# A twelve-layer decoder: paired score matmuls and fillers, state-space tables and scan over 128 partitions, another form of the wide attentions' first sum

### What does this kernel compute?

```python
# layer 0 cross-attention: 16 heads of 8 over 6404 keys
q, k, v = x @ Wq + bq, ctx @ Wk + bk, ctx @ Wv + bv
y = softmax(q_h @ k_h.T * scale) @ v_h          # for each head, then @ Wo + bo
# layer 1 and 2 self-attention: 16 heads of 8 over 1024 tokens (layer 1 causal)
# layer 1 and 2 cross-attention: 8 and 16 heads of 64 over 6404 keys
# layer 3 self-attention: rank 64, softmax over 1024 tokens
# layer 3 cross-attention ends in a diagonal state-space layer:
dtA = dt[:, None] * A                            # A, C: (128 channels, 64 states), complex
dC = C * (exp(dtA) - 1.0) / A
K = 2.0 * einsum('dn,dnl->dl', dC, exp(dtA[:, :, None] * arange(L))).real
y = causal_convolution(x, K) + x * D_skip        # L = 1024
```

### Which lines change?

In l0xs, l1a and l2a the scores of two tiles, an even `k` and `k + 1`, are issued one right after the other, once the waits of both are met. In l1a and l2a, `turn_sums`, `spread` and `output`, the three short steps that close a unit, each first issue 3, 2 and 2 matmuls `stream_rows` (128x128 by 128x512, f16) whose result is overwritten, and `spread` and `output` do so before they wait for VectorE. In the wide attentions the first tile that VectorE sums in a unit is written as `pr * 0.0 + pr` and not by a copy, and GpSimd's fill of the two rows of ones in `kb_ones` comes after the signal `const`, with a semaphore of its own. The state-space tables and the scan hold channels 0 to 63 on partitions 0 to 63 and channels 64 to 127 on partitions 64 to 127, and the loop of the scan is unrolled.

```diff
@@ -1015,16 +1015,15 @@
                 eng.wait_ge(made, 2)
-                eng.memset(kb_ones[64:66, :, :], 1.0).then_inc(made, 1)
+                eng.memset(ones[:, :], 1.0).then_inc(made, 1)
                 eng.wait_ge(made, 3)
-                eng.memset(ones[:, :], 1.0).then_inc(made, 1)
-                eng.wait_ge(made, 4)
                 if nk > SC:
                     eng.memset(real_row[:, :], 0.0).then_inc(made, 1)
+                    eng.wait_ge(made, 4)
+                    eng.memset(real_row[0:last_rows, :], 1.0).then_inc(made, 1)
                     eng.wait_ge(made, 5)
-                    eng.memset(real_row[0:last_rows, :], 1.0).then_inc(made, 1)
-                    eng.wait_ge(made, 6)
                 eng.sem_inc(const, 1)
+                eng.memset(kb_ones[64:66, :, :], 1.0).then_inc(ones_made, 1)
                 for k in range(n_exp):
@@ -1146,6 +1145,8 @@
                         qs, ks = slice(hf * BANK, (hf + 1) * BANK), slice(i * P, (i + 1) * P)
+                        if k == 0:
+                            eng.wait_ge(ones_made, 1)
                         if i == 0:
@@ -1438,7 +1439,7 @@
                                 eng.wait_ge(sum_ready, u - 1)
-                            eng.tensor_copy(to, pr).then_inc(vec_summed, 1)
+                            eng.scalar_tensor_tensor(to, pr, 0.0, pr, ALU.mult, ALU.add).then_inc(vec_summed, 1)
                         else:
@@ -1679,7 +1680,13 @@
                         u, i = divmod(k, NKT)
-                        scores(k)
+
+                        if k % 2 == 0:
+                            for j in range(k, min(k + 2, n_exp)):
+                                if j >= RB:
+                                    eng.wait_ge(e_ready, j - RB + 1)
+                            for j in range(k, min(k + 2, n_exp)):
+                                scores(j)
                         for lot, (a, m) in enumerate(rounds):
@@ -2090,6 +2097,7 @@
                         slot = take()
+                        stream_rows(slot[:, 0:BANK], 3)
                         for tt in range(4):
@@ -2097,8 +2105,9 @@
+                        slot = take()
+                        stream_rows(slot[:, 0:BANK], 2)
                         eng.wait_ge(rec_ready, u + 1)
-                        slot = take()
                         for tt in range(4):
@@ -2116,7 +2126,13 @@
                         i = k - start[u]
-                        scores(k)
+
+                        if k % 2 == 0:
+                            for j in (k, k + 1):
+                                if j >= RB:
+                                    eng.wait_ge(e_ready, j - RB + 1)
+                            scores(k)
+                            scores(k + 1)
@@ -2929,9 +2946,11 @@
             def _(eng):
-                eng.dma_start(prm[:, 0, :], t["l3x_logdt"].partition_broadcast(N)).then_inc(loaded, 16)
-                eng.dma_start(prm[:, 1:5, :], t["l3x_ssm"]).then_inc(loaded, 16)
-                eng.dma_start(steps[:, :], t["l3x_steps"].partition_broadcast(N)).then_inc(loaded, 16)
+                for h in range(2):
+                    rows, ds = slice(N * h, N * h + N), slice(DH * h, DH * h + DH)
+                    eng.dma_start(prm[rows, 0, :], t["l3x_logdt"][ds].partition_broadcast(N)).then_inc(loaded, 16)
+                    eng.dma_start(prm[rows, 1:5, :], t["l3x_ssm"][:, :, ds]).then_inc(loaded, 16)
+                eng.dma_start(steps[:, :], t["l3x_steps"].partition_broadcast(P)).then_inc(loaded, 16)
@@ -2958,8 +2977,8 @@
                 for i, dst in ((1, re), (2, ang)):
-                    chain.did(eng.tensor_tensor(dst[:, :, :], col[:, i, :].unsqueeze(2).to_broadcast([N, D, B]),
-                                                steps[:, :].unsqueeze(1).to_broadcast([N, D, B]), ALU.mult))
+                    chain.did(eng.tensor_tensor(dst[:, :, :], col[:, i, :].unsqueeze(2).to_broadcast([P, DH, B]),
+                                                steps[:, :].unsqueeze(1).to_broadcast([P, DH, B]), ALU.mult))
                 chain.settle()
@@ -3031,8 +3050,10 @@
                 eng.wait_ge(tables, 1)
-                for b in range(B):
-                    mm = eng.matmul(kp[:, b:b + 1], gr[:, :, b], ones[:, :], start=True, stop=True)
+                for h in range(2):
+                    rows = slice(N * h, N * h + N)
+                    for b in range(B):
+                        mm = eng.matmul(kp[rows, b:b + 1], gr[rows, :, b], ones[rows, :], start=True, stop=True)
                 mm.then_inc(products, 1)
@@ -3098,7 +3122,7 @@
                             o = (i * 2 + c) * B
-                            mm = eng.matmul(ps[0:N, s_bank(g), o:o + B], zin[:, g % 2, i, c * N:(c + 1) * N],
+                            mm = eng.matmul(ps[half(g * GD), s_bank(g), o:o + B], zin[:, g % 2, i, c * N:(c + 1) * N],
                                             xr[:, :, g * GD + i], start=True, stop=True)
@@ -3111,8 +3135,9 @@
                     o = ps[0:B, d // WD, (d % WD) * B:(d % WD) * B + NC - 1]
-                    eng.matmul(o, tab.gr[:, d, 0:B], st[:, 0, 0:NC - 1, d], start=True, stop=False)
-                    mm = eng.matmul(o, tab.gi[:, d, 0:B], st[:, 1, 0:NC - 1, d], start=False, stop=True)
+                    r = half(d)
+                    eng.matmul(o, tab.gr[r, d % DH, 0:B], st[r, 0, 0:NC - 1, d % DH], start=True, stop=False)
+                    mm = eng.matmul(o, tab.gi[r, d % DH, 0:B], st[r, 1, 0:NC - 1, d % DH], start=False, stop=True)
                     if d % WD == WD - 1:
@@ -3172,22 +3198,16 @@
                 chain.settle()
-                with eng.Fori(0, NC - 2) as j:
-                    chain.enter(j, 5)
-                    now, new = st[:, :, bass.ds(j, 1), :], st[:, :, bass.ds(j + 1, 1), :]
-                    chain.did(eng.tensor_tensor(t1[:, :, :], now.rearrange("p c o d -> p (c o) d"),
-                                                z32r.unsqueeze(1).to_broadcast([N, 2, D]), ALU.mult))
-                    chain.did(eng.tensor_tensor(t2[:, 0, :], st[:, 1, bass.ds(j, 1), :].rearrange("p o d -> p (o d)"),
-                                                neg_zi[:, :], ALU.mult))
-                    chain.did(eng.tensor_tensor(t2[:, 1, :], st[:, 0, bass.ds(j, 1), :].rearrange("p o d -> p (o d)"),
-                                                z32i, ALU.mult))
+                for j in range(NC - 2):
+                    now, new = st[:, :, j, :], st[:, :, j + 1, :]
+                    chain.did(eng.tensor_tensor(t1[:, :, :], now, z32r.unsqueeze(1).to_broadcast([P, 2, DH]), ALU.mult))
+                    chain.did(eng.tensor_tensor(t2[:, 0, :], st[:, 1, j, :], neg_zi[:, :], ALU.mult))
+                    chain.did(eng.tensor_tensor(t2[:, 1, :], st[:, 0, j, :], z32i, ALU.mult))
                     chain.settle()
...
                     chain.settle()
-                    new = new.rearrange("p c o d -> p (c o) d")
                     chain.did(eng.tensor_tensor(new, new, t1[:, :, :], ALU.add))
                     chain.settle()
-                chain.leave(NC - 2)
                 chain.settle()
@@ -3998,7 +4018,7 @@
         tab = Env()
-        tab.zr, tab.zi, tab.gr, tab.gi = (ph.sb(x, [SSM_N, D, SSM_B + 1]) for x in ("zr", "zi", "gr", "gi"))
+        tab.zr, tab.zi, tab.gr, tab.gi = (ph.sb(x, [P, D // 2, SSM_B + 1]) for x in ("zr", "zi", "gr", "gi"))
         tab.kd = ph.sb("kd", [P, SSM_B + 1])
...
         l3_film_ssm_ffn(env, t, cT, tab)

...
```

More of the change, by code:

```diff
@@ L942, in wide_attention @@
         k_here = [ph.sem(f"k_here{b}") for b in range(2)]
-        v_half = ph.sem("v_half")
+        v_half, ones_made = ph.sem("v_half"), ph.sem("ones_made")
         bias_in, const, made = ph.sem("bias_in"), ph.sem("const"), ph.sem("made")
@@ L2909, in l3_state_tables @@
 def l3_state_tables(env, t, tab):
-    nc, N, B = env.nc, SSM_N, SSM_B + 1
+    nc, N, B, DH = env.nc, SSM_N, SSM_B + 1, D // 2
     zr, zi, gr, gi = tab.zr, tab.zi, tab.gr, tab.gi
@@ L2918, in l3_state_tables @@
     with Phase(env, "l3k") as ph:
[L2919 to L2923, removed]
+        prm = ph.sb("prm", [P, 5, DH])
+        steps = ph.sb("steps", [P, B])
+        ones = ph.sb("ones", [P, 1])
+        re, ang, turns, sc = (ph.sb(x, [P, DH, B]) for x in ("re", "ang", "turns", "sc"))
+        col = ph.sb("col", [P, 8, DH])
         kp = ph.ps("kp", [P, B])
@@ L2941, in _ @@
             def _(eng):
-                eng.wait_ge(loaded, 48)
+                eng.wait_ge(loaded, 80)
                 eng.activation(prm[:, 0, :], prm[:, 0, :], ACT.Exp).then_inc(act_done, 1)
@@ L3015, in _ @@
                 chain.settle()
-                bc = lambda a: a.unsqueeze(2).to_broadcast([N, D, B])
+                bc = lambda a: a.unsqueeze(2).to_broadcast([P, DH, B])
                 tmp, tmp2 = sc[:, :, :], ang[:, :, :]
@@ L3033, in _ @@
                 eng.wait_ge(tables, 1)
-                for b in range(B):
```

(22 more changed lines are left out.)

### Where does the old version spend its time?

One profiled execution on the slowest core, in us unless ns is written; L12 is line 12 of the kernel. 1 busy time (PEld: TensorE's weight loads), 2 busy tenths in 40 slices (PEclk: granted clock), 3 DMA queues, 4 the chain that ended last, 5 costly groups with the idle time before them and its releaser, 6 DMA issues. The chain is left out here.

```text
span 8403.3 us, 109653 instructions
## 1 busy us (share of the span) xinstructions
PE 7204.2 (86%) x38716; PEld 3164.5 (38%) x38717; DVE 5415.9 (64%) x8319; ACT 3438.5 (41%) x5970; POOL 3038.3 (36%) x2426
## 2 busy tenths in 40 slices
PE   7998899999678799999697999999999955777555
PEld 6886222222243343443322433444344321223244
DVE  4554788788534467665474666666666568888753
ACT  2332467776422244444253444444444421222311
POOL 1110000000000088888002888888888840000000
PEclk8988899999796799999887999999999976888856
DMA  1000000000000111010001111111101000000000
GB/s 33 2 1 2 17 9 6 9 8 5 32 1 10 28 29 42 15 41 1 20 7 28 29 42 30 26 42 30 42 14 41 1 13 1 1 0 0 1 3 12
DMA packets 63887, 141.08 MB, mean 17 GB/s; under 512 B 17529, under 2 KB 32386, under 8 KB 58787
## 3 DMA queue, kind: packets, MB, share of 16 engines
q1 hardware_dynamic: 62978, 133.99, 6.2%
q10 hardware_dynamic: 384, 0.39, 0.0%
HBM read 77.87 MB, written 33.95 MB: 13 GB/s over the span
## 5 line engine op out<-in xcount | busy, mean ns | idle before, releaser
L1044 POOL TENSOR_TENSOR l2x_acc<-l2x_acc,l2x_PR 128x512 f32<-128x512 f32 (+1 forms) x1430 | 1826.9, 1310 | 251.5 <-ACT l2x_PR L1281 246.7
L1281 ACT ACTIVATE l2x_PR<-l2x_ring_b 128x512 f32<-128x512 f32 x1632 | 910.6, 598 | 1030.8 <-PE l2x_ring_b L1154 1022.9
L1368 DVE TENSOR_REDUCE l2x_mx<-l2x_ring_a 128x1 f32<-128x1024 f32 x768 | 907.0, 1219 | 352.7 <-PE l2x_ring_a L1113 337.5
L1740 ACT ACTIVATE l0xs_PR<-l0xs_ring_b 128x512 f32<-128x512 f32 x1632 | 883.8, 601 | 439.4 <-PE l0xs_ring_b L1655 432.7
L1772 DVE TENSOR_REDUCE l0xs_mx<-l0xs_ring_a 128x1 f32<-128x1024 f32 x768 | 904.8, 1220 | 240.6 <-PE l0xs_ring_a L1626 234.7
L1044 POOL TENSOR_TENSOR l1x_acc<-l1x_acc,l1x_PR 128x512 f32<-128x512 f32 x710 | 907.9, 1311 | 124.1 <-ACT l1x_PR L1281 122.0
L1165 PE MATMUL l2x_oacc<-l2x_PR,l2x_V 128*64 128x512 f32 x3264 | 779.4, 603 | 0.0
L1281 ACT ACTIVATE l1x_PR<-l1x_ring_b 128x512 f32<-128x512 f32 x816 | 453.5, 598 | 540.0 <-PE l1x_ring_b L1154 535.9
L1154 PE MATMUL l2x_ring_b<-l2x_qb,l2x_kb_ones 66*128 66x512 f16 x1632 | 621.8, 381 | 0.0
L1153 PE MATMUL l2x_ring_b<-l2x_qa,l2x_ka 128*128 128x512 f16 x1632 | 620.8, 380 | 0.4 <-ACT l2x_PR L1281 0.4
L2440 POOL COPY l0f_w_s<-l0f_w_all 128x768 f32 x17 | 14.0, 822 | 1633.1 <-DMA l0f_w_all<-in_l0f_w 1390.8
(11 more groups left out here) (809 smaller groups left out, 11943.4 us busy)
## 6 DMA issues: line engine op xcount, KB each, us to landing
l2x_ka<-l2x_k_parts SPq DMA_DIRECT2D x28, 816.0 KB
l2x_k_parts<-l2x_stage SPq DMA_DIRECT2D x84, 256.0 KB
l2x_kb_ones<-l2x_k_parts SPq DMA_DIRECT2D x14, 816.0 KB
l1x_ka<-l1x_k_parts SPq DMA_DIRECT2D x12, 816.0 KB
l1x_k_parts<-l1x_stage SPq DMA_DIRECT2D x36, 256.0 KB
l0f_w_all<-in_l0f_w SPq DMA_DIRECT2D x1, 6528.0 KB, 18.2
l1x_kb_ones<-l1x_k_parts SPq DMA_DIRECT2D x6, 816.0 KB
l1x_ka<-l1x_stage SPq DMA_DIRECT2D x24, 128.0 KB
```

Source lines behind the costliest of these rows:

```text
L1044: eng.tensor_tensor(to, to, pr, ALU.add).then_inc(summed, 1)
L1281: eng.activation(PR[:, k % NP_, :], ring_b[:, k % RB, :], ACT.Exp, scale=scale).then_inc(e_ready, 1)
L1368: eng.tensor_reduce(m[:, tt, c:c + 1], slot[:, :], AX.X, ALU.max).then_inc(a_free, 1)
L1740: eng.activation(PR[:, k % NP_, :], ring_b[:, k % RB, :], ACT.Exp, scale=scale).then_inc(e_ready, 1)
```

### How long did it take before?

| | |
|---|---|
| median of 3 runs | 8346.72 us |
| profiled execution | 8405.07 us, span 8403.3 us |
| TensorE busy | 7204.2 us (86%), mean granted clock 0.892 of full |
| VectorE busy | 5415.9 us (64%) |
| ScalarE busy | 3438.5 us (41%) |
| GpSimd busy | 3038.3 us (36%) |
| l1a, from to | 2541 to 2845 us |
| l2a | 4174 to 4490 us |
| l0xs | 926 to 2202 us |
| l1x | 2853 to 3975 us |
| l2x | 4496 to 6700 us |
| l3k | 7920 to 8030 us |

### What was expected?

Two stages were taken as bound by VectorE chains, four others by TensorE with the engines feeding it back. Terms of 43 + 32 + 28 + 40 + 20 = 163 us less, taken as 155, gave 8192 us, range 8120 to 8265.

### What happened to the run time?

The edit saved 1.0% of the run time.

The kernel takes 8271.78 us (median of 6 runs, 8258.23 to 8305.17) against 8351.76 us before (median of 6, 8334.8 to 8384.1): a ratio of 0.990 with an interval of 0.9876 to 0.9924, about 80 us less. 8192 us were forecast, with a range of 8120 to 8265. The direction held; the gain is half of the forecast one.

What follows compares the result with a forecast made beforehand.

Steps and rivals of the forecast that it cites:

- the state-space layer: Tables and scan, taken as VectorE chains: half the elements a partition, 43 us and 32 us less.
- 43 us for the tables: State-space tables: with 128 partitions each VectorE pass has half the elements, 43 us less of a 110 us stage.
- 32 us for the scan: Scan, thirty iterations: half the elements and no loop gap take each from 2.57 to 1.5 us, 32 us less.
- The first sum: Last units of l1x and l2x: replacing the 17.2 us copy saves 14 us each, 28 less.
- should not be held: Last unit of l1x: VectorE's adds beside the same GpSimd stream take 1.65 us, so the new form shouldn't wait.
- The adds that I took as proof: VectorE's adds beside the same GpSimd stream in l1x, 1.65 us each, from which the new form was judged free.
- Scores in pairs in the first cross-attention: l0xs: adjacent 26-row matmuls run together in 0.39 us; every eighth tile of 1632 gains 0.2 us, 40 less.
- VectorE's feedback would cap the gain: First cross-attention: VectorE, 77% busy, limits what the pairs of scores gain; no separate size given.
- The feared fall of the granted clock: First cross-attention: packed pairs idle TensorE, clock 0.97 to about 0.8, 200 us come back: 8385 us; slower had chance 0.02.
- Token attentions: l1a and l2a, 304 and 316 us: fillers and pairs save 20 us for both, the least certain term.
- The seven filler matmuls: Units of l1a and l2a: they fill TensorE's waits for VectorE and cost 1.5 to 3 us where not hidden.
- The sum: Whole kernel: the terms add to 163 us less, taken as 155 because guesses at overlap tend to be too kind.

### Why was the prediction half right?

**The measured gain is the state-space layer, and that term was right.** With its tables and scan over 128 partitions and nothing else of the change, the kernel took 8279.34 us against 8352.13 for the kernel before, timed beside it, a ratio of 0.9908 (0.9884 to 0.9932); with everything but that, 8348.3 us, a ratio of 1.0003 (0.9988 to 1.0018). The whole change gave 0.990 (0.9876 to 0.9924), 80 us less, of which this layer alone brings 73. The prediction had 43 us for the tables and 32 us for the scan; the traces show 44 (109.9 to 65.9 us) and 35 (76.1 to 41.5 us). Its reasoning, that both are serial chains on VectorE whose instructions shorten with half the elements a partition, held: a pass over 4224 elements a partition took 4.55 us and one over 2112 takes 2.36 us; an iteration of the scan fell from 2.57 to 1.39 us, estimated at 1.5: small instructions don't halve (0.61 to 0.39 us), but the loop's gap of 0.42 us went. Twice as many matmuls that load half as many weight columns took the same 15 us.

**The first sum: wrong, 28 us less forecast, 13 us more measured.** A copy of VectorE in the last unit of each of the two long wide attentions took 17.2 us beside GpSimd, and the change writes it in another form (a multiply-add of the tile with itself). The step that failed was that the new form "should not be held", taken from VectorE's adds beside the same GpSimd stream, the longest of which took 1.65 us. The copy's replacement took 17.4 us. With a form that isn't held at all (a maximum over an axis of length one, 0.69 us) the wait went to the next instruction, a two-input add of 16.84 us, and TensorE's gap stayed at 13.1 us. With every second tile of the last unit taken from GpSimd the wait shrank to 10.6 us and the gap to 6.6 us. So what VectorE waits for is GpSimd's queue, and an unheld form only hands the wait on to the next instruction: in the last unit, with no maxima left to compute, six exponentials come every 5.5 us, which are 7.3 us of adds at 1.22 us each, so GpSimd falls behind. The held instruction starts with GpSimd 7 or 8 tiles behind ScalarE and ends within 0.6 us of the end of GpSimd's run of 17 adds (9 in the run with fewer tiles). TensorE waits for the sum that is held, so the exponentials stop 6 us into the wait and the queue runs empty. The adds that I took as proof ran where GpSimd was 0 to 4 tiles behind, with few exceptions; there VectorE gets in between two of GpSimd's adds even when these come without a gap, over 150 times in the trace of the whole change. What decides between getting in and waiting for the whole queue stays open.

The rest of the loss is in the ordinary units: the first sums, 46 of the 48, take 0.95 us instead of 0.69, and GpSimd's adds 1.320 us instead of 1.310. With the copy l1x took 1144.6 to 1145.9 us and l2x 2221.9 to 2224.1 in four executions; with the multiply-add 1149.3 twice, and 2233.9 and 2234.2; with the maximum 1144.5 and 2220.3. The later fill of the rows of ones is in the kernels with the last two forms alike, so it costs nothing that shows. The Trainium skill (SBUF — State Buffer, SBUF: two separate sides) says that VectorE in a two-port mode or with two SBUF inputs and GpSimd take a shared pair of ports as an exclusive lock for a whole instruction. These runs agree in which forms are held: the two-input add, the multiply-add and the copy, and not the one-input maximum. A wait for one whole instruction of GpSimd, 1.26 us here, would fit the at most 1.8 us that such instructions of the whole change took elsewhere; the 17.4 us that one took, while 13 further adds of GpSimd started, goes beyond it.

**Scores in pairs in the first cross-attention: wrong, 40 us less forecast, nothing measured.** The prediction took adjacent short score matmuls to run together and guessed a gain of 0.2 us for every eighth tile. The step that failed was to count TensorE time that pairs save as saved time of the stage. TensorE's busy time there fell by 28 us (1204 to 1176), and the stage stayed at 1275.7 us, because its idle time grew as much (72 to 99 us). A pair needs two of three score banks free at once, and the waits of TensorE's matmuls for ScalarE grew from 25.6 to 48.9 us; that this is the cause is argued, as no kernel with a fourth bank was run. That VectorE's feedback would cap the gain was half of it: with its maxima over half the scores the stage took 1230.1 us with single scores, 46 us less, but 1256.1 us with pairs. The feared fall of the granted clock to about 0.8 didn't come, it stayed at 0.97 to 0.98.

**Token attentions: right in direction, 20 us less forecast, 28 us measured** (307.3 to 290.4 and 324.3 to 313.2 us), with granted clocks of 0.69 to 0.81 and 0.81 to 0.89. The seven filler matmuls at a unit's end were taken as filling waits for VectorE; what goes with the gain is the clock. In layer 1, with 56 filler matmuls more, TensorE was busy 263.3 us instead of 283.8. Fillers alone gave 298.4 and 311.8 us at 0.77 and 0.89. Pairs alone gave 324.1 us at a clock of 0.64 in layer 1, worse than before, and 313.7 us at 0.84 in layer 2. Layer 2 takes the same time at 0.84 as at 0.89, so the clock isn't all of it there. Why the two add up in layer 1, where pairs alone harm, stays open.

**The sum.** The 75 us of the state-space layer and the 20 of the token attentions came as forecast or a little better; the 28 of the first sum and the 40 of the pairs didn't come, and 13 were lost. The stages together give about 95 us less, the timed runs 80 (63 to 104 by the interval). The prediction took 8 us off its sum of 163 because guesses at overlap tend to be too kind; that was far too little for two terms in which waits were guessed and not read.

### What carries over to other kernels?

A chain that runs on one engine with half its partitions idle can be priced from its rows, here to within 3 us: spread it over all partitions and unroll its loop. A long VectorE instruction beside a busy GpSimd says more about GpSimd's queue than about its own form: shorten the queue, or keep the path to TensorE's output clear of VectorE's copies and two-input instructions there. Before pairing matmuls, ask whether the banks they fill come free in pairs; and busy time that ran beside other matmuls isn't time to be won.

### What did the runs show of the hardware?

- A VectorE instruction of 0.7 to 1.75 us elsewhere took 17.18, 17.44, 16.84 and 10.6 us beside GpSimd adds without a gap; in three of the cases GpSimd's run was 17 adds in 20.8 us, in the fourth 9 adds in 11.0 us, and VectorE's instruction ended within 0.6 us of its end. GpSimd was 7 or 8 tiles behind ScalarE then. At 0 to 4 tiles behind VectorE got in between two adds without a gap, over 150 times in one trace, and GpSimd's next add took 1.7 us instead of 1.26. A maximum over an axis of length one took 0.67 to 0.69 us in all 52 places.
- A stage's length went with its granted clock at almost equal work: l1a had 307.3 us at 0.69, 298.4 at 0.77, 290.4 at 0.81, and 324.1 at 0.64. Between two executions of untouched code (l0a) 0.81 against 0.97 over the first 171 us went with 48 us in the whole stage.
- 66 matmuls with 128 weight columns of 64 rows, and 132 with 64 columns, each took about 15 us as a group, both at a clock of 0.50.
